# Moving the layer norm's normalisation from ScalarE to VectorE, and the variance's epsilon from GpSimd to VectorE

## The diff under test

The four normalising instructions of a block move from ScalarE (`x * rstd + shift`) to VectorE (`(x - mean) * rstd`), in both norms. VectorE also adds epsilon to the variance, as a ninth operation of its statistics. GpSimd's chain falls from eight operations to five: the addition of epsilon, the negated mean and the shift are gone. VectorE no longer waits at the head of its statistics for its previous ones to be done. The scheduler's jobs get new engines and durations (`stats` 2.0 to 2.1, `dev` 2.8 to 2.0, `apply` 1.35 on ScalarE to 1.4 on VectorE), so the orders, banks and fillers are planned anew.

```diff
@@ -66,8 +66,8 @@
 VALUES = 1
 ROPE_OPS = 7
 SPLIT_OPS = 5
-STAT_OPS = 8
-ROOT_OPS = 8
+STAT_OPS = 9
+ROOT_OPS = 5
 ANGLE_OPS = 10
 LOADS = 2 * SLOTS * 16
 
@@ -222,9 +222,9 @@
             n = u
             unit = GROUPS * (n // SPANS)
             job(("xload", n), "SP", 0.45, at, [("xt", n - 2, 1), ("rot", 0, n - 2) if n < SPANS else begun(at - SLACK)], (4.8, 9.5)[n] if n < 2 else 4.2)
-            job(("stats", n), "DVE", 2.0, at, [("xload", n), ("apply", n - 2), *([("apply", 0)] if n == 1 else []), begun(at - SLACK)])
-            job(("dev", n), "POOL", 2.8, at, [("stats", n), ("apply", n - 1)])
-            job(("apply", n), "ACT", 1.35, at, [("dev", n)])
+            job(("stats", n), "DVE", 2.1, at, [("xload", n), ("apply", n - 2), *([("apply", 0)] if n == 1 else []), begun(at - SLACK)])
+            job(("dev", n), "POOL", 2.0, at, [("stats", n), ("apply", n - 1)])
+            job(("apply", n), "DVE", 1.4, at, [("dev", n)])
             for k in range(KT):
                 job(("xt", n, k), "PE", 0.44, at, [("apply", n), ("xt", n, k - 1), ("qk", unit - 1, c, 1), ("v", unit // 2 - 1, c, SUB - 1)])
                 with_bank(("xt", n, k), ("xt", n, k), "ACT", 0.55, at)
@@ -303,9 +303,9 @@
                 for a in range(2):
                     job(("proj", n, a), "PE", 0.9, at + 0.1, [("divide",), ("proj", n, a - 1)])
                     with_bank(("proj", n, a), ("proj", n, a), "DVE", 0.65, at + 0.1, [("out", ("lead", n, a))])
-            job(("stats3", n), "DVE", 2.0, at + 0.1, [("out", ("proj", n, 1)), ("apply3", n - 1)])
-            job(("dev3", n), "POOL", 2.8, at + 0.1, [("stats3", n), ("apply3", n - 1)])
-            job(("apply3", n), "ACT", 1.35, at + 0.1, [("dev3", n)])
+            job(("stats3", n), "DVE", 2.1, at + 0.1, [("out", ("proj", n, 1)), ("apply3", n - 1)])
+            job(("dev3", n), "POOL", 2.0, at + 0.1, [("stats3", n), ("apply3", n - 1)])
+            job(("apply3", n), "DVE", 1.4, at + 0.1, [("dev3", n)])
             for k in range(KT):
                 job(("xt3", n, k), "PE", 0.44, at + 0.2, [("apply3", n), ("xt3", n, k - 1), ("xt3", n - 1, KT - 1)])
                 with_bank(("xt3", n, k), ("xt3", n, k), "ACT", 0.55, at + 0.2)
...
@@ -1055,20 +1051,6 @@
                         act.wait_ge(s_ostore[i % 2], 16 * (i // 2))
                     nc.scalar.activation(o_raw[:, i % 2, :], out_bank, ACT.Copy).then_inc(s_lift, 1)
 
-                def normalise(n):
-                    half = n % 2
-                    act.wait_ge(s_root, ROOT_OPS * (n + 1))
-                    for j in range(SUB):
-                        ins = nc.scalar.activation(xin[:, half, j, :], xin[:, half, j, :], ACT.Identity, bias=shift[:, j:j + 1], scale=rstd[:, j:j + 1])
-                    ins.then_inc(s_xn, 1)
-
-                def normalise3(n):
-                    act.wait_ge(s_root3, ROOT_OPS * (n + 1))
-                    f = finish_set(n)
-                    for j in range(SUB):
-                        ins = nc.scalar.activation(normed3[f][:, j, :], mid[f][:, j, :], ACT.Identity, bias=shift3[:, j:j + 1], scale=rstd3[:, j:j + 1])
-                    ins.then_inc(s_xn3, 1)
-
                 def modulus(n):
                     act.wait_ge(s_power, 2 * n + 2)
                     nc.scalar.activation(power[finish_set(n)], power[finish_set(n)], ACT.Sqrt).then_inc(s_modulus, 1)
@@ -1094,10 +1076,6 @@
                         fetch_keys(*name[1:])
                     elif name[0] == "lift":
                         lift(*name[1:])
-                    elif name[0] == "apply":
-                        normalise(name[1])
-                    elif name[0] == "apply3":
-                        normalise3(name[1])
                     elif name[0] == "sin":
                         table(name[1])
                     elif name[0] == "modulus" and name[1] == FINAL:
@@ -1110,8 +1088,6 @@
                 def block_stats(n):
                     half = n % 2
                     base = STAT_OPS * n
-                    if n:
-                        dve.wait_ge(s_stat, base)
                     dve.wait_ge(s_xin[half], 16 * (n // 2 + 1))
                     for j in range(SUB):
                         nc.vector.bn_stats(stats[:, j, :], xin[:, half, j, :]).then_inc(s_stat, 1)
@@ -1120,18 +1096,36 @@
                         dve.wait_ge(s_xn, n - 1)
                     for j in range(SUB):
                         nc.vector.bn_aggr(mv[:, half, j, :], stats[:, j, :]).then_inc(s_stat, 1)
+                    dve.wait_ge(s_stat, base + 8)
+                    nc.vector.tensor_scalar(variance[:, half, :], mv[:, half, :, 1], EPS, None, ALU.add).then_inc(s_stat, 1)
+
+                def normalise(n):
+                    half = n % 2
+                    dve.wait_ge(s_root, ROOT_OPS * (n + 1))
+                    for j in range(SUB):
+                        ins = nc.vector.tensor_scalar(xin[:, half, j, :], xin[:, half, j, :], mv[:, half, j, 0:1], rstd[:, j:j + 1],
+                                                      ALU.subtract, ALU.mult)
+                    ins.then_inc(s_xn, 1)
 
                 def block_stats3(n):
                     base = STAT_OPS * n
                     emptied(dve, ("proj", n, 1))
                     if n:
-                        dve.wait_ge(s_stat3, base)
                         dve.wait_ge(s_xn3, n)
                     for j in range(SUB):
                         nc.vector.bn_stats(stats3[:, j, :], mid[finish_set(n)][:, j, :]).then_inc(s_stat3, 1)
                     dve.wait_ge(s_stat3, base + 4)
                     for j in range(SUB):
                         nc.vector.bn_aggr(mv3[:, j, :], stats3[:, j, :]).then_inc(s_stat3, 1)
+                    dve.wait_ge(s_stat3, base + 8)
+                    nc.vector.tensor_scalar(variance3[:, :], mv3[:, :, 1], EPS, None, ALU.add).then_inc(s_stat3, 1)
+
+                def normalise3(n):
+                    dve.wait_ge(s_root3, ROOT_OPS * (n + 1))
+                    for j in range(SUB):
+                        ins = nc.vector.tensor_scalar(normed3[finish_set(n)][:, j, :], mid[finish_set(n)][:, j, :], mv3[:, j, 0:1], rstd3[:, j:j + 1],
+                                                      ALU.subtract, ALU.mult)
+                    ins.then_inc(s_xn3, 1)
 
                 def invert(n):
                     f, rows = finish_set(n), slice(0, heads_by_memory(n) * P // HEADS)
@@ -1241,6 +1235,8 @@
                     kind = name[0]
                     if kind == "stats":
                         block_stats(name[1])
+                    elif kind == "apply":
+                        normalise(name[1])
                     elif kind == "rope":
                         rope(dve, nc.vector, *name[1:])
                     elif kind == "out":
@@ -1261,25 +1257,21 @@
                         last_result(name[2])
                     elif kind == "stats3":
                         block_stats3(name[1])
+                    elif kind == "apply3":
+                        normalise3(name[1])
 
             @block.gpsimd
             def _(pool):
-                def inverse_deviation(base, chain, mean_var, var, centre, guess, correction, result, shift):
-
-                    nc.gpsimd.tensor_scalar(var, mean_var[:, :, 1], EPS, None, ALU.add).then_inc(chain, 1)
-                    nc.gpsimd.tensor_scalar(centre[:, :], mean_var[:, :, 0], -1.0, None, ALU.mult).then_inc(chain, 1)
+                def inverse_deviation(base, chain, var, guess, correction, result):
+                    nc.gpsimd.tensor_tensor(guess[:, :], var, power_t[:, :], ALU.pow).then_inc(chain, 1)
                     pool.wait_ge(chain, base + 1)
-                    nc.gpsimd.tensor_tensor(guess[:, :], var, power_t[:, :], ALU.pow).then_inc(chain, 1)
+                    nc.gpsimd.tensor_tensor(correction[:, :], guess[:, :], guess[:, :], ALU.mult).then_inc(chain, 1)
+                    pool.wait_ge(chain, base + 2)
+                    nc.gpsimd.tensor_tensor(correction[:, :], correction[:, :], var, ALU.mult).then_inc(chain, 1)
                     pool.wait_ge(chain, base + 3)
-                    nc.gpsimd.tensor_tensor(correction[:, :], guess[:, :], guess[:, :], ALU.mult).then_inc(chain, 1)
+                    nc.gpsimd.tensor_scalar(correction[:, :], correction[:, :], -0.5, 1.5, ALU.mult, ALU.add).then_inc(chain, 1)
                     pool.wait_ge(chain, base + 4)
-                    nc.gpsimd.tensor_tensor(correction[:, :], correction[:, :], var, ALU.mult).then_inc(chain, 1)
-                    pool.wait_ge(chain, base + 5)
-                    nc.gpsimd.tensor_scalar(correction[:, :], correction[:, :], -0.5, 1.5, ALU.mult, ALU.add).then_inc(chain, 1)
-                    pool.wait_ge(chain, base + 6)
                     nc.gpsimd.tensor_tensor(result[:, :], guess[:, :], correction[:, :], ALU.mult).then_inc(chain, 1)
-                    pool.wait_ge(chain, base + 7)
```

(9 more changed lines are left out.)

## The program it belongs to

```python
def _layernorm(x, axis=-1, eps=1e-05):
    m = jnp.mean(x, axis=axis, keepdims=True)
    v = jnp.var(x, axis=axis, keepdims=True)
    return (x - m) / jnp.sqrt(v + eps)
...
        qkv = x @ w_qkv
        Q, K, V = (qkv[:, :, 0], qkv[:, :, 1], qkv[:, :, 2])
        Q = apply_rope(Q)
        K = apply_rope(K)
        attn = jnp.einsum('bqhd,bkhd->bhqk', Q, K) * scale
        attn = jnp.where(causal, attn, jnp.asarray(NEG_INF, attn.dtype))
        attn = jax.nn.softmax(attn, axis=-1)
        out = jnp.einsum('bhqk,bkhd->bqhd', attn, V).reshape(B, S, dim)
        return out @ w_proj + b_proj
...
        real = jnp.einsum('bti,io->bto', x, jnp.cos(theta + theta_noise))
        imag = jnp.einsum('bti,io->bto', x, jnp.sin(phi + phi_noise))
        return jnp.sqrt(real * real + imag * imag)
    x = L0_attn_x
    x = x + _L0_attn_ref(_layernorm(x, axis=-1), L0_attn_w_qkv, L0_attn_w_proj, L0_attn_b_proj)
    x = x + _L0_ffn_ref(_layernorm(x, axis=-1), L0_ffn_theta, L0_ffn_phi, L0_ffn_theta_noise, L0_ffn_phi_noise)
```

## Where the time went without the edit

| what | value |
|---|---|
| median of three runs | 2075.44 us |
| profiled execution, its own time | 2075.44 us |
| its span in the profile | 2073.7 us |
| mean granted clock of TensorE | 0.992 |
| TensorE busy | 2028.7 us (98%) |
| VectorE busy | 1493.0 us (72%) |
| ScalarE busy | 1403.4 us (68%) |
| GpSimd busy | 871.7 us (42%) |
| chain that ended last: TensorE, ScalarE, issue, DMA, GpSimd, VectorE | 83%, 6%, 3%, 3%, 2%, 2% |

### One profiled run, no edit

One profiled execution on the slowest core, in us unless ns is written; L12 is line 12 of the kernel. 1 busy time (PEld: TensorE's weight loads), 2 busy tenths in 40 slices (PEclk: granted clock), 3 DMA queues, 4 the chain that ended last, 5 costly groups with the idle time before them and its releaser, 6 DMA issues.

```text
span 2073.7 us, 39127 instructions
## 1 busy us (share of the span) xinstructions
PE 2028.7 (98%) x13124; PEld 877.2 (42%) x13124; DVE 1493.0 (72%) x2724; ACT 1403.4 (68%) x2705; POOL 871.7 (42%) x1336
## 2 busy tenths in 40 slices
PE   7999999999999999999999999999999999999988
PEld 5333343344443444444443444434444344433335
DVE  4858878877768777786767768787676877678423
ACT  2455667777667666776667676687666767677673
POOL 3334426353433435544263453447343353630252
PEclk9999999999999999999999999999999999999999
DMA  5322322232222322232222212333222232320031
GB/s 144 80 47 86 88 62 78 78 95 72 72 74 61 90 77 73 88 95 73 66 86 80 81 58 65 95 97 88 78 62 76 66 95 77 89 80 17 28 123 44
DMA packets 120552, 159.90 MB, mean 77 GB/s; under 512 B 30746, under 2 KB 82586, under 8 KB 120346
## 3 DMA queue, kind: packets, MB, share of 16 engines
q1 hardware_dynamic: 118480, 154.18, 25.4%
q10 hardware_dynamic: 1872, 3.21, 0.8%
HBM read 88.89 MB, written 50.85 MB: 67 GB/s over the span
## 4 chain that ended last, share of the span: by engine, by line
PE 83%; ACT 6%; issue 3%; DMA 3%; POOL 2%; DVE 2%; SPq 1%; ACTq 0%; DVEq 0%; POOLq 0%
PE banks L938 21%; PE banks L916 21%; PE banks L953 20%; PE banks L871 5%; PE banks L882 5%; ACT probs L1049 3%; PE banks L914 3%; PE banks L898 3%; PE banks L834 2%; DVE chunk_max L1195 1%; ACT inverse L1069 1%; ACT xin L1062 1%; PE banks L823 1%; DMA stack_k<-split 1%; POOL guess L1272 1%
## 5 line engine op out<-in xcount | busy, mean ns | idle before, releaser
L1195 DVE TENSOR_REDUCE chunk_max<-banks 128x1 f32<-128x512 f32 (+3 forms) x2240 | 1350.4, 667 | 393.6 <-PE banks L916 389.3
L1049 ACT ACTIVATE probs<-banks 128x512 f32<-128x512 f32 (+1 forms) x2240 | 1141.3, 601 | 384.7 <-PE banks L938 302.3
L916 PE MATMUL banks<-stack_k,stack_q 96*128 96x512 bf16 (+3 forms) x2560 | 730.5, 351 | 4.9 <-DVE chunk_max L1195 2.1
L938 PE MATMUL banks<-stack_q,stack_k 99*128 99x512 bf16 (+3 forms) x2560 | 695.1, 350 | 11.7 <-ACT probs L1049 9.2
L953 PE MATMUL banks<-probs,v_one 128*17 128x512 f32 (+3 forms) x5120 | 527.7, 532 | 4.2 <-POOL probs L1337 3.1
L938 PEld LDWEIGHTS banks<-stack_q,stack_k 99*128 99x128 bf16 x2560 | 231.9, 97 | 393.8 <-ACT probs L1049 206.4
L916 PEld LDWEIGHTS banks<-stack_k,stack_q 96*128 96x128 bf16 x2560 | 239.8, 98 | 240.4 <-DVE chunk_max L1195 75.7
L1337 POOL TENSOR_SCALAR_AFFINE_SELECT probs<-probs 128x512 f32<-128x512 f32 x256 | 160.7, 638 | 220.0 <-ACT probs L1049 219.5
L953 PEld LDWEIGHTS banks<-probs,v_one 128*17 128x17 f32 x5120 | 119.0, 96 | 288.6 <-issue 192.2
L914 PE MATMUL banks<-diag_mask,ident_bf 128*128 128x128 bf16 x1024 | 200.7, 223 | 6.2 <-DMA stack_k<-split 4.4
L587 POOL TENSOR_TENSOR turned<-raw,cos_t 128x512 f32<-128x512 f32 x62 | 78.9, 1273 | 290.7 <-ACT raw L1011 287.6
(11 more groups left out here) (134 smaller groups left out, 1181.2 us busy)
## 6 DMA issues: line engine op xcount, KB each, us to landing
split<-parts SPq DMA_DIRECT2D x64, 384.0 KB, 2.7
stack_q<-split SPq DMA_DIRECT2D x384, 64.0 KB, 2.2
stack_k<-split SPq DMA_DIRECT2D x354, 64.0 KB, 2.2
sums<-o_raw SPq DMA_DIRECT2D x64, 256.0 KB, 2.2
rot<-raw SPq DMA_DIRECT2D x246, 64.0 KB, 2.0
xin<-x SPq DMA_DIRECT2D x16, 512.0 KB, 4.0
heads_t<-sums SPq DMA_DIRECT2D x26, 256.0 KB
mid<-x SPq DMA_DIRECT2D x13, 512.0 KB, 4.0
```

What stands on the lines that cost most here:

```text
L916: mm = nc.tensor.matmul(bank[:, n * wide:(n + 1) * wide], stack_q[u % 2][0:SPLIT_ROWS, t, h + n, j * P:(j + 1) * P], stack_k[u % 2][0:SPLI ...
L938: mm = nc.tensor.matmul(bank[:, a * wide:(a + 1) * wide], stack_k[u % 2][0:ROWS, j // SUB, first + a, (j % SUB) * P:(j % SUB + 1) * P], st ...
L1049: nc.scalar.activation(probs[:, g % PROBS, first:first + many, w0:SPAN], bank, ACT.Exp).then_inc(s_exp, 1)
L1195: nc.vector.tensor_reduce(to, bank[:, 0:count * wide].rearrange("p (h n) -> p h n", h=count), AX.X, ALU.max).then_inc(s_emptied["DVE"], 1)
```

## Expected

TensorE was taken to bound the kernel. Gains of 1.5 to 2.5 us at the start, 1.4 us in the last block and 0.5 us in two blocks before it summed to about -4 us: 2071.5 us, between 2063.5 and 2079.5.

## On the chip

New time over old: 1.0147, so slower.

The changed kernel takes 2107.18 us (median of four, 2105.7 to 2108.38), the kernel before 2075.84 us beside it: a ratio of 1.0147, with a 95% interval of 1.013 to 1.0165. It is 1.5% slower, where 0.2% faster was forecast. The profiled execution took 2102.79 us, less than any of the four, and its span is 2101.0 us; so the profile shows 27 of the 31 us.

The account below looks back on a forecast made before the run.

Parts of the forecast that it names:

- That TensorE bounds the kernel, so that work moved between ScalarE and VectorE is off the path in the middle: Steady stretch of 460 us: TensorE busy 456.45 us, so moved work is off the path if engines' lists stay in step.
- That VectorE takes some 40 us more in all: Whole kernel: VectorE takes some 40 us more, ScalarE gives up some 70; neither priced in the middle.
- That the plan may add or remove a few us: Whole kernel: the scheduler's new plan changes orders everywhere and may add or remove a few us, unreadable from the rows.
- The gain of 1.5 to 2.5 us at the start and 1.4 us in the last block: Norm on the path only at the two ends: -1.5 to -2.5 us at the start, -1.4 us in the last block.
- one pass: One norm pass at the start: -0.6 us from the deviation chain, about -0.8 us from normalising, together about -1.4 us.
- The way to the other side: Each of 32 blocks: VectorE waits for GpSimd's deviation, starving TensorE, 0.3 us lost each, 2081 us; slower by over 0.2%: 0.17.

## Afterwards

### Why the prediction was wrong

The main cause: a `tensor_scalar` that the change put on VectorE stood still, wherever GpSimd was running an instruction, until that one had ended, in a plan that left no room for it. It befell 80 of the 160 added instructions, and each of the 80 ended within 0.15 us behind the end of a GpSimd instruction. The normalising ones took up to 2443 ns where the shortest took 399, the additions of epsilon up to 1236 ns where the shortest took 170, about 49 us of standing still in all. With the same plan, waits and places, but the instructions in forms that don't stand still (one that also writes out its accumulator; a reduction for the variance), the kernel took 2066.15 us, 41 us below the changed kernel's 2107.18 us and 9 us below the kernel before. Two parts of the arithmetic are changed in that run (epsilon is left out, and the normalised values differ), so it is a measurement of time and no replacement.

What the standing still costs depends on the plan. With the changed kernel's instructions and a plan built on the durations that they really take, there were still about 44 us of standing still, but TensorE was busy for 457.10 of 460 us in the steady stretch from 580 to 1040 us, as before the change (456.45; changed kernel 449.63). The middle, from the second norm's first normalising instruction to the last of its first 13 blocks, took 1408.1 us, against 1404.6 before and 1432.0 in the changed kernel. With that plan the kernel took 2094.37 us all the same: it was some 15 us behind the kernel before after the first 271 us, where none of its `tensor_scalar` instructions took over 412 ns, and 21 us behind by 479 us.

- **That TensorE bounds the kernel, so that work moved between ScalarE and VectorE is off the path in the middle.** This is the step that failed. It is right for ordinary work, and wrong for instructions that stand still. TensorE was busy for 456.45 of 460 us before, but only while VectorE emptied its banks in time. In the changed kernel it waited 20.3 us for the reductions of the maxima (2.1 before), idled 19 us more in all, and was busy 8.1 us more. Most of that goes with the granted clock, which fell from 1.00 to 0.97 and 0.98 in two stretches of 200 us (mean of the whole span 0.989, before 0.992).
- **That VectorE takes some 40 us more in all.** The mis-sized term. It took 100.6 us more (1493.0 to 1593.6). The estimate of 0.25 to 0.4 us for one normalising instruction was good for the shortest, 0.399 us, but the mean was 0.65 us (83.7 us for 128); the epsilon, set at 0.15 us, has a mean of 0.68 us (21.7 us for 32). ScalarE gave up 53.2 us (1403.4 to 1350.2) where some 70 were expected; that had no price in the sum. Both engines' share of the span had been read, 72% and 42%, but not that they could block each other. The rows of before could not show it for this instruction: there VectorE had hardly any `tensor_scalar`, and its `bn_stats`, of 400 to 429 ns, never stood still.
- **That the plan may add or remove a few us.** It holds in one sample and not in another: the kernel before with four durations of its scheduler moved by 0.1 us or less took 2077.86 us against 2075.21 us, but the plan on true durations lost some 15 us near the start, for a reason that stays open. The scheduler had planned 1.4 us for a block's four normalising instructions that took 2.6 us on average. Told so, it lost 3.5 us in the middle instead of 27.4, and gave back most of what it won by its worse start.
- **The gain of 1.5 to 2.5 us at the start and 1.4 us in the last block.** At the start, from the landing of x to the end of the first block's normalising, the chain fell from 7.1 us (5.03 to 12.11) to 5.8 us (5.43 to 11.18): 1.3 us, near the 1.4 forecast for one pass. It didn't last. The 2240 activations in which ScalarE exponentiates the scores show how far a kernel has come: at the 100th of them the changed kernel was 1.4 us ahead, at the 200th, near 256 us, level with the kernel before. In the last block the steps from the end of the projection to TensorE's transposes fell only from 10.4 us (2049.04 to 2059.47) to 9.5 us (2077.09 to 2086.56), since the epsilon took 1.10 and the four normalising instructions 3.38 us; in the run in forms that don't stand still they take 8.6 us (2041.53 to 2050.16), a gain of 1.8.
- **The way to the other side**, VectorE waiting for GpSimd's deviation behind a rope operation of 1.28 us, named the right two engines, GpSimd's operations of 1.28 us and the starving of the maxima, but the wrong mechanism, and its price of 0.3 us a block (2081 us) was far too low. The waits for the deviation that the profile names add up to 16 us, and to 20 us in the run that is faster than the kernel before. What cost the time was VectorE's own instruction standing behind GpSimd's, with no dependence between them, 1.5 us for each of the 32 blocks on average. The direction was given a chance of 0.17.

The cost of the standing still shows in two more runs. With the epsilon alone taken out of the `tensor_scalar`, the changed kernel took 2094.4 us, 13 us less for 16 us less of busy VectorE. One `tensor_scalar` of 128x4 per block, added to the kernel before and read by nobody, took 22.9 us for 5.5 us of work and made it 0.44% slower (0.30 to 0.58).

Without the standing still the time, 2066.15 us, lies within the forecast range, but that is in part luck. It is 0.9961 of the kernel before (0.9949 to 0.9973), some 9 us less where 4 were forecast, and the gain isn't at the ends: by the 449th of the exponentiations that run was 2.6 us behind the kernel before, and by the last one 5.6 us ahead. The 8 us were won in the middle, where the prediction had priced nothing. That run's normalising instructions are also slower than the plain ones that were forecast.

With those normalising instructions left out altogether, VectorE was busy for 54 us less and the time fell by 12 us more, to 2054.41 us. So ordinary work is cheap, while the exchange of the forms, 37 us less of busy VectorE, was worth 41. Why is only argued: the standing still comes in lumps of one to four us, for which the plan had left no room, and in which all of TensorE's banks for the maxima seem to fill, as at 704.52 us, where four normalising instructions took 4.07 us and TensorE then stood for 2.45 us and ran at a mean clock of 0.86 over the 25 us around it. That a plan with room lost only 3.5 us in the middle speaks for it.

### What to carry to other kernels

Before a `tensor_scalar` goes to VectorE in a kernel whose GpSimd is busy, look at the durations and not only at the shares: 32 instructions of four elements per partition, 0.17 us alone, cost 9 us where GpSimd ran long instructions beside them, in a plan that didn't know of them. In the profile after, a group whose median or longest is far above its shortest, with nothing in the idle column, may be one that stands still; put its ends beside GpSimd's, where 80 of 80 fell within 0.15 us here. Such work stays on ScalarE, or takes a form that isn't blocked (the variance by `tensor_reduce`, `bn_stats` and the accumulating form kept their durations to within 30 ns in the run that used them), or a plan that allows for the long durations. Look at such a plan's start and middle apart: here it repaired the one and spoiled the other. Short GpSimd instructions beside it should help too; no run tried that.

### What the runs showed of the hardware

- An instruction of VectorE that is blocked counts as busy from its issue: 1.10 us for four elements per partition, done 0.02 us after GpSimd's instruction ended. A blocked one of 128x256 ended 0.14 to 0.15 us after it, in the changed kernel as in the run with true durations.
- Instructions in a row are blocked again and again: four normalising ones took 4.07 us while GpSimd went through four of its own. No single one took longer than 2443 ns, near GpSimd's longest of 2397 ns. As a rule each waited for one GpSimd instruction that was running when it began; 13 of the 80 waited for one that began up to 0.09 us after them. Fifteen that began more than 0.09 us ahead of GpSimd's next instruction were done in their usual 0.40 us.
- GpSimd's instructions were not slower for it. Its three rope groups of 128x512 have means of 1274, 1277 and 1284 ns in the changed kernel and 1273, 1274 and 1284 ns before. What they lost waiting in between isn't shown.
- The accumulating form of the same 128x256 instruction is slower alone (0.53 us, and 0.08 us for the read of the accumulator, against 0.40 us) and faster in company, where the plain form had a mean of 0.65 us. By the Trainium skill, page "SBUF — State Buffer", section "Who interferes with whom", it is the form of `tensor_scalar` that doesn't take the shared ports; the trace agrees, 523 to 540 ns in every one of the 64 instructions of the first norm.
- A `tensor_scalar` of 128x256 with its two scalars read per partition took 0.40 us, and one of 128x512 with immediates 0.41 us, in the kernel before and in the changed one. The runs do not tell why the smaller one is no faster.
